# The head of an MoE-plus-attention-pooling program: the first input transfer, the constants and the first batch's slots in another order

### What does this kernel compute?

```python
lap_x = yp_x[:, :, :-2] - 2.0 * y + yp_x[:, :, 2:]     # neighbours along the features
lap_y = yp_y[:, :-2, :] - 2.0 * y + yp_y[:, 2:, :]     # neighbours along the tokens
u = zX * lap_x + zY * lap_y + zR * y * (1.0 - y)       # zX, zY, zR: one number per batch
logits = u @ router_weight                             # 8 experts
top_vals, top_idx = jax.lax.top_k(logits, 2)
scores = jax.nn.softmax(top_vals)
gu = u @ gate_up_proj[e] + gate_up_proj_bias[e]        # for the token's two experts
down = act(gu) @ down_proj[e] + down_proj_bias[e]
x = x + sum(scores * down)
x = x + ffn(attention_pooling(x))
```

### What does the change do?

SyncE's first transfer is X of batch 0; the scales, the router's weights and raw_db follow it. ScalarE starts with an activation on one column of ones, which brings its table load ahead of the first wait for X; its wait for the scale steps moves behind `x_rounded(0)`. VectorE's memset of dn_bias and the two bias instructions become `biases`, placed in step 0 behind `x_low(1)`; the diagonal is written first and counts as the first of `matrix_ready`; the late constants and the five other matrices become `constants_late`, behind `x_low(0)`. TensorE starts when the diagonal is there; it waits for the other matrices in step 0 ahead of the group, and for the router's weights in the first routing. In step 1 the routing of batch 0 stands ahead of the group instead of behind it, ScalarE's `transposed(0)` ahead of `weights_rounded(1)`, and `slots_of(0)` ahead of the pair addition instead of behind it.

```diff
 @block.sync
+            sp.dma_start(X[:, 0:TB, 0:H], x_v[0]).then_inc(x_loaded[0], 16)
             for i, z in enumerate((zx, zy, zr)):
...
-            load_x(0)
             load_x(1)
 @block.scalar
                 if after is not None:
                     x_rounded(*after)
+                if n == 1:
+                    transposed(*last)
                 weights_rounded(n)
-                if last is not None:
+                if n >= 2:
                     transposed(*last)
...
+            a.wait_ge(pool_const, 2)
+            a.activation(warm[:], ones_b[:, 0:1], ACT.Copy)
+            x_rounded(0, 0, 0)
             a.wait_ge(z_step, N_Z)
-            x_rounded(0, 0, 0)
             flow_begun(0, 0, 0)
 @block.tensor
                 if n >= 1:
                     u_transposed(n - 1)
+                if n == 1:
+                    route(0)
                 wait_count(pe, u_ready, n)
+                if n == 0:
+                    pe.wait_ge(matrix_ready, 3)
                 for g in range(2):
...
-                if n >= 1:
+                if n >= 2:
                     route(n - 1)
                 if n == 1:
                     ranks(0)
...
                 pe.wait_ge(uT_ready, 2 * n + 2)
+                if n == 0:
+                    pe.wait_ge(router_loaded, 16)
...
-            pe.wait_ge(matrix_ready, 3)
-            pe.wait_ge(router_loaded, 16)
+            pe.wait_ge(matrix_ready, 1)
 @block.vector
-            dve.memset(dn_bias[:].rearrange("p e h -> p (e h)").bitcast(F32), 0.0).then_inc(bias_cleared, 1)
             dve.memset(ones2[:].bitcast(F32), 0.0).then_inc(z_step, 1)
-            dve.wait_ge(z_loaded, 48)
...
             dve.tensor_copy(token_f[:], token_i[:]).then_inc(z_step, 1)
+            dve.wait_ge(pool_const, N_CONST_A)
+            dve.tensor_copy(diff[:, SELF], ident[:]).then_inc(matrix_ready, 1)
+            dve.wait_ge(z_loaded, 48)
...
+            def constants_late():
+                dve.wait_ge(z_step, N_Z)
+                dve.memset(pad_row[:, TOKEN:TOKEN + 1], NOWHERE)
+                dve.memset(follow[:, :, 0:1], 0.0)
+                dve.tensor_copy(base_b[0:1], base_i[0:1])
+                dve.tensor_copy(base_f[:], base_i[:, :, 0]).then_inc(matrix_ready, 1)
+                dve.wait_ge(diff_step, DIFF_STEPS)
+                dve.tensor_copy(diff[:, 0:5], diff_f).then_inc(matrix_ready, 1)
+
+            def biases():
+                dve.memset(dn_bias[:].rearrange("p e h -> p (e h)").bitcast(F32), 0.0).then_inc(bias_cleared, 1)
+                dve.wait_ge(bias_loaded, 16 * BIAS_DMAS)
+                dve.tensor_copy(flat_db[:, 0, :], raw_db[:]).then_inc(bias_step, 1)
...
                 if n + 1 < B:
                     x_low(n + 1)
+                if n == 0:
+                    biases()
                 if n == 1:
                     split(0)
                     best_two(0)
+                    slots_of(0)
...
-                if n == 1:
-                    slots_of(0)
                 if n >= 2:
                     split(n - 1)
...
             x_low(0)
+            constants_late()
             straight(B, 2, step_a)
```

More of the change, by code:

```diff
@@ L176, in adaln_ffn_kernel @@
                 ones_b = sb("ones_b", [P, P], BF16)
+                warm = sb("warm", [P, 1])
                 zs = sb("zs", [P, 5, B])
@@ L1129, in _ @@
         def _(dve):
-            dve.memset(dn_bias[:].rearrange("p e h -> p (e h)").bitcast(F32), 0.0).then_inc(bias_cleared, 1)
             dve.memset(ones2[:].bitcast(F32), 0.0).then_inc(z_step, 1)
-            dve.wait_ge(z_loaded, 48)
-            dve.tensor_scalar(zs[:, ZRN, :], zs[:, ZR, :], -1.0, None, ALU.mult).then_inc(z_step, 1)
-            dve.scalar_tensor_tensor(out=zs[:, SLOPE, :], in0=zs[:, ZX, :], scalar=-2.0, in1=zs[:, ZR, :],
-                                     op0=ALU.mult, op1=ALU.add).then_inc(z_step, 1)
             dve.memset(flow[:, :, :, CHOICE:W], 0.0).then_inc(z_step, 1)
@@ L1145, in _ @@
             dve.tensor_copy(token_f[:], token_i[:]).then_inc(z_step, 1)
+            dve.wait_ge(pool_const, N_CONST_A)
+            dve.tensor_copy(diff[:, SELF], ident[:]).then_inc(matrix_ready, 1)
+            dve.wait_ge(z_loaded, 48)
+            dve.tensor_scalar(zs[:, ZRN, :], zs[:, ZR, :], -1.0, None, ALU.mult).then_inc(z_step, 1)
+            dve.scalar_tensor_tensor(out=zs[:, SLOPE, :], in0=zs[:, ZX, :], scalar=-2.0, in1=zs[:, ZR, :],
+                                     op0=ALU.mult, op1=ALU.add).then_inc(z_step, 1)
@@ L1146, in _ @@
             dve.wait_ge(z_step, 10)
             dve.memset(ones2[0:2].bitcast(F32), 1.0).then_inc(z_step, 1)
[L1148 to L1154, removed]
@@ L1155, in _ @@
-            dve.wait_ge(pool_const, N_CONST_A)
-            dve.tensor_copy(diff[:, SELF], ident[:]).then_inc(matrix_ready, 1)
-            dve.wait_ge(bias_loaded, 16 * BIAS_DMAS)
-            dve.tensor_copy(flat_db[:, 0, :], raw_db[:]).then_inc(bias_step, 1)
-            dve.wait_ge(bias_step, 1)
-            dve.tensor_tensor(flat_db[:, 1, :], raw_db[:], flat_db[:, 0, :].bitcast(F32),
-                              ALU.subtract).then_inc(bias_step, 1)
+            def constants_late():
[6 more added lines that the diff above has]
+                dve.tensor_copy(diff[:, 0:5], diff_f).then_inc(matrix_ready, 1)
@@ L1165, in x_low @@
+            def biases():
+                dve.memset(dn_bias[:].rearrange("p e h -> p (e h)").bitcast(F32), 0.0).then_inc(bias_cleared, 1)
+                dve.wait_ge(bias_loaded, 16 * BIAS_DMAS)
+                dve.tensor_copy(flat_db[:, 0, :], raw_db[:]).then_inc(bias_step, 1)
+                dve.wait_ge(bias_step, 1)
+                dve.tensor_tensor(flat_db[:, 1, :], raw_db[:], flat_db[:, 0, :].bitcast(F32),
+                                  ALU.subtract).then_inc(bias_step, 1)
             def x_low(n):
```

### What did one profiled run look like?

The page is one execution under the profiler, slowest core; times in us unless marked ns, Lnnn a source line. Parts: engine busy times, 40 slices in busy tenths (PEclk is TensorE's granted clock), DMA queues, the critical chain, the costliest instruction groups (busy, mean ns, idle before and its releaser), DMA issues. The chain is left out here.

```text
span 449.8 us, 8322 instructions
## 1 busy us (share of the span) xinstructions
PE 366.1 (81%) x2222; PEld 303.9 (68%) x2222; DVE 342.5 (76%) x845; ACT 211.7 (47%) x364; POOL 169.8 (38%) x186
## 2 busy tenths in 40 slices
PE   0969787758899899999999999994398947987872
PEld 0858676746777788788888888883245536886761
DVE  5688899967777887788877877873799465778882
ACT  3725444312434344444434444342356456799971
POOL 5026777777734433245433333335100032031121
PEclk9969899658999999999999999999589959799975
DMA  6996622256644333233332322110998100036355
GB/s 197 369 315 208 248 102 90 98 172 205 200 140 122 98 97 94 80 108 102 97 97 85 105 87 91 44 49 16 382 355 301 39 0 0 1 48 93 49 78 109
DMA packets 41325, 58.13 MB, mean 129 GB/s; under 512 B 6462, under 2 KB 30914, under 8 KB 41154
## 3 DMA queue, kind: packets, MB, share of 16 engines
q1 hardware_dynamic: 31106, 36.62, 25.7%
q0 software_dynamic: 10176, 20.98, 15.8%
HBM read 31.15 MB, written 27.34 MB: 130 GB/s over the span
## 5 line engine op out<-in xcount | busy, mean ns | idle before, releaser
L594 POOL DMA_INDIRECT y_rows<-outs,slot_dst x71 | 72.4, 1019 | 117.5 <-ACT outs L688 104.7
L574 POOL DMA_INDIRECT regions<-flow,slots x64 | 69.1, 1080 | 42.9 <-DVE slots L1260 25.1
L910 PE MATMUL gu_banks<-gu_hi,rowT_hi 128*128 x142 | 60.0, 422 | 1.9 <-DVE rowT_lo L1330 1.9
L910 PE MATMUL gu_banks<-gu_hi,rowT_lo 128*128 x142 | 56.6, 399 | 0.0
L910 PE MATMUL gu_banks<-gu_lo,rowT_hi 128*128 x142 | 56.6, 398 | 0.0
L1342 DVE TENSOR_TENSOR gu_sum<-gu_banks,gu_bias 128x512 f32<-128x512 f32 x71 | 48.7, 687 | 9.3 <-issue 5.3
L1330 DVE TENSOR_TENSOR rowT_lo<-bank,rowT_hi 128x512 fp32r<-128x512 f32 (+1 forms) x37 | 24.8, 670 | 30.8 <-ACT rowT_hi L670 30.8
L675 ACT ACTIVATE gelu<-gu_sum 128x512 f32<-128x512 f32 (+1 forms) x37 | 22.8, 615 | 50.8 <-DVE gu_sum L1350 49.7
L680 ACT ACTIVATE actT_hi<-bank 128x512 fp32r<-128x512 f32 (+1 forms) x37 | 21.5, 581 | 42.7 <-PE bank L940 42.7
L910 PE MATMUL bank<-dn_hi,actT_hi 128*128 x142 | 41.1, 289 | 0.0
L910 PE MATMUL bank<-dn_hi,actT_lo 128*128 x142 | 40.0, 282 | 0.0
(11 more groups left out here) (313 smaller groups left out, 962.8 us busy)
## 6 DMA issues: line engine op xcount, KB each, us to landing
rows<-regions SPq DMA_DIRECT2D x71, 136.0 KB, 2.1
picks<-y_rows SPq DMA_DIRECT2D x16, 512.0 KB, 7.2
X<-in_x SPq DMA_DIRECT2D x8, 512.0 KB, 8.4
gu_lo<-in_L_ffn_gate_up_proj SPq DMA_DIRECT2D x8, 512.0 KB, 7.9
out<-X SPq DMA_DIRECT2D x7, 512.0 KB, 7.0
out<-ffn_sum POOLq DMA_DIRECT2D x7, 512.0 KB, 5.6
dn_lo<-in_L_ffn_down_proj SPq DMA_DIRECT2D x8, 256.0 KB, 8.7
gu_bias<-_L_ffn_gate_up_proj_bias SPq DMA_DIRECT2D x1, 2048.0 KB, 10.2
```

What stands on the lines that cost most here:

```text
L574: pool.indirect_dma_start(out=regions, out_offset=bass.IndirectOffsetOnAxis(ap=slots[:, n, c, t:t + 1], axis=0), in_=flow[:, n % FS, t, :] ...
L594: pool.indirect_dma_start(out=y_rows, out_offset=bass.IndirectOffsetOnAxis(ap=slot_dst[:, m:m + 1], axis=0), in_=outs[:, m % UNROLL, :], i ...
L910: mm = pe.matmul(acc, left[:, cols], right[:, ds(expert), part, :].rearrange("p e f -> p (e f)"), start=(not begun and part == 0 and left ...
```

### How long did it take before?

| | us |
|---|---|
| median of 3 runs | 450.09 |
| lowest, highest | 449.05, 450.28 |
| the profiled execution | 451.54 |
| its span, first to last instruction | 449.8 |
| TensorE busy | 366.1 (81%) |
| VectorE busy | 342.5 (76%) |
| ScalarE busy | 211.7 (47%) |
| GpSimd busy | 169.8 (38%) |

### Faster or slower?

New time over old: 0.9933, so faster.

The changed kernel takes **446.97 us** (median of 6 runs, 446.6 to 448.3) against 449.92 for the kernel before (6 runs beside it, 448.95 to 451.34). The ratio is 0.9933, with a 95% interval of 0.9911 to 0.9954: about 2.95 us, between 2.1 and 4.0. The forecast was 444.8 in a range of 443.3 to 447.0, so it holds in sign and, at its very edge, in size; 5.3 us were forecast.

What follows compares the result with a forecast made beforehand. The head was taken as bound by VectorE's row up to the addresses, hanging on batches 0 and 1's slots; 4.6 + 0.7 = 5.3 us off the median of 450.09 gave 444.8, range 443.3 to 447.0.

Steps and rivals of the forecast that it cites:

- The structure: Head up to the expert blocks: VectorE's row to the addresses ends it; an untouched chain of 356.7 us follows.
- 4.6 + 0.7: End of the head: 4.6 us earlier from batch 1's slots plus 0.7 more on VectorE, together 5.3 us.
- the slack of 0.74: Batch 7's flow tile: GpSimd finishes 0.74 us before VectorE wants it, which caps VectorE's extra gain.
- VectorE's 1.34: Batch 4's flow tile: VectorE gains up to 1.34 us if ScalarE's wait for batch 0's landing goes.
- X first: Start of the head: X lands at 4.4 instead of 6.8, TensorE starts at 7.35, 3.5 us earlier.
- Constants in step 0: Step 0: the other five matrices cost nothing, the biases 0.4 us; both additions end at 15.8.
- Slots ahead: Step 1: batch 0's slots at 23.9 instead of 29.42; VectorE's second addition ends at 26.3, 4.3 us earlier.
- The stall ahead of the routing: Step 1: TensorE waits 0.9 us for ScalarE's copies before batch 0's routing.
- To those slots: From step 1 to batch 1's slots: between 3.7 and 5.05 us earlier, 4.6 taken.
- the 4.3 of the second addition: Step 1: VectorE ends its second addition at 26.3 instead of 30.6, 4.3 us earlier.
- Half level in one group: Rival, step 1: the stall halves TensorE's level in the second group, adding 1.9 us; 446.7 us; chance 0.11.
- The gain is hidden: Rival: batch 0's scatters land no earlier than 50.57, so step 4 starts as before; 450.1 us; chance 0.05.

Runs made afterwards that it cites:

- e3: Changed kernel with the three scales issued from ScalarE's queue instead of SyncE's; 449.43 us, ratio 0.9998 to the kernel before.
- e5: Changed kernel with VectorE's steps on the scales moved behind x_lo of batch 0; 448.99 us, ratio 0.9983 to the kernel before.
- e8: Changed kernel with X of batch 0 as SyncE's fourth transfer, behind the three scales; 448.70 us, ratio 0.9966 to the kernel before.
- e4: Changed kernel with the memset of dn_bias back ahead of VectorE's wait for the scales; 448.09 us, ratio 0.9934 to the kernel before.
- e7: Changed kernel with fourteen unread matmuls behind the rank matmuls of step 1; 448.18 us, ratio 0.9954 to the kernel before.
- e9: e7 with SyncE's 2 MB transfer of gu_bias waiting until batch 0's scatters have landed; 447.42 us, ratio 0.9935 to the kernel before.
- e10: e9 with five more unread matmuls in the stall ahead of batch 0's routing in step 1; 446.80 us, ratio 0.9932 to the kernel before.
- e12: e11 without the wait of the gu_bias transfer for batch 0's scatters; 444.84 us, ratio 0.9891 to the kernel before.
- e6: Changed kernel with both VectorE moves, the dn_bias memset of e4 and the scales' steps of e5; 446.65 us, ratio 0.9923 to the kernel before.
- e11: e10 with VectorE's scales' steps behind the first x_lo and the dn_bias clearing ahead of both; 444.24 us, ratio 0.9879 to the kernel before.

### Why was the prediction right in sign and near its edge in size?

- *The structure held.* The end of the head is VectorE's row up to the addresses, what follows is of one length in this pair (356.3 us for 356.7), and the gain there is that of batch 1 plus 0.7 that GpSimd's chain caps. The forecast was 4.6 + 0.7; measured at the addresses 2.8 + 0.7 = 3.50 (batch 7's flow tile is done at 78.14 instead of 80.94, and the slack of 0.74 is used up). VectorE's 1.34 came free as supposed, and 0.35 of it is given back at 78.17. That they came free hung on the 1.2 us between the eighth scatter and the transfer of gu_bias, which the prediction did not look at. (One instruction in the stretch of the earlier trace rows does show idle time, 0.18 us at 69.46; nothing hangs on it.)
- *X first: a term of the wrong size that stayed hidden.* The scales were to land at 5.2, at most 5.8. Behind the 512 KB of X they landed 4.61, 5.51 and 6.56, zR 4.2 us after its issue instead of 3.0. x_lo started at 7.03 (forecast 5.9, bounds to 6.5), TensorE at 8.52 (7.35). But e3, e5 and e8 started x_lo anywhere from 5.52 to 8.18, and the pair addition stayed within 0.16 us. The term is hidden, not harmless: TensorE's groups ended at 15.42 instead of 14.2, and by e4, where the second addition starts 0.11 us behind them, they alone would have held it to 15.5 (an estimate), 0.4 us ahead of where VectorE's row put it. (The sum 7.35 + 6.64 is 14.0; the end of the last matmul makes it 14.2.)
- *Constants in step 0: the step that failed.* "The other five matrices stay where they are, at 8.39 + 0.49, since GpSimd makes them … so that costs nothing." They came at 9.48, 1.09 later, since x_lo, moved ahead of them, holds up GpSimd while it makes them; and it was VectorE's row behind them, not TensorE's wish for them, that set step 0's end. With 0.37 us of idle before the clearing the row ended at 14.6 instead of 13.4, the second addition at 17.22 (15.94 + 1.28) instead of 15.8. Against 19.02 before that is 1.8 gained in place of 3.2: 1.4 us of the forecast's 5.3, of which 1.0 are the matrices (the multiply behind them starts at 9.89 instead of 8.9). e4 shows that it is this row: with the clearing taken out, the pair addition moves by 2.41 us, and the second addition by 0.97, up to where TensorE's group holds it.
- *Slots ahead: right.* From the second addition of batch 0 on, the logits, the slots and batch 1's second addition kept the forecast's distances within 0.2 us: that addition ends at 27.85 (26.57 + 1.28) in place of 26.3, the same 1.5 late. The stall ahead of the routing was 0.74 us (forecast 0.9).
- *To those slots: too high a choice between the bounds.* Between 3.7 (nothing more gained) and 5.05 (the idles gained too) I took 0.3 more than the 4.3 of the second addition. The level fell in the middle of the pair, the idles stayed (0.33 at 35.35), and the 2.76 us of the second addition became 2.5 at batch 1's slots and 2.8 at batch 7's flow tile, where 0.3 more were forecast. With the level kept (e7, e9, e10) batch 1's slots come 1.2 us earlier after its pair addition, which is the other bound.
- *The rivals.* "Half level in one group" did not happen in the profile of after, but in four of nine kernels with this order, at 1.18 us (forecast 1.9). So its 0.11 was too little for this order, whatever this profile shows. The Trainium skill (TensorE: Matmul & The Clock Gate, section "HAM oscillation — how this bites in real kernels") tells of a kernel that waited for data between groups of matmuls and began every group throttled again; its waits were several times as long as the stall of 0.74 us here, after which the level fell in some executions only, so no run here tests that case. "The gain is hidden" is the landing that e7 and e12 show: in after it was missed by the 1.2 us between the eighth scatter's issue and that of gu_bias. SyncE's transfers do come forward with ScalarE's work, as the prediction had it; that is just what lets gu_bias overtake the scatters in e12, and in e7, where the half level had also made the scatter 1.19 us later (38.64 for 37.45).

Of the 5.3 us forecast, then, 1.5 went in step 0 and 0.3 in the pair of batch 2, which leaves the 3.50 of the addresses. That is less than the 3.7 of the forecast's own lower bound, and the median moved by 2.95; the result lies inside the range by 0.03 us, and only because the range was drawn wide enough for "half level in one group" (446.7), which did not happen in this profile. The sign was understood; that the size still fits is luck.

### What carries over to other kernels?

When work is moved to an earlier place, ask not only what its engine had to do there, but what the other engines do at that time: x_lo went into the one stretch in which GpSimd was making the matrices, and of the 2.35 us that it had gained 1.09 were lost on the matrices. Before an input is brought forward, find the row of work on one engine that ends last and see whether the input starts it; here the clearing of a table inside that row was worth 0.97 us at batch 0's second addition (e4), X's place in the queue nothing (e8). Then look for the next engine in line: with the clearing gone it was TensorE, and the scales' steps, worthless before, brought 1.17 us more (e6). A large transfer with no hurry should wait for the small ones on which a buffer depends: one line brought a landing 6 us forward (e11 against e12), and the addresses 0.73.

### What was not expected of the hardware?

- Three transfers of 4 KB, issued 0.5 us apart behind one of 512 KB, land 0.9 to 1.05 us apart (4.61, 5.51, 6.56; zR 4.2 us after its issue), and sooner ahead of it (zR 3.0 us after issue in the earlier trace rows, 3.7 in e8).
- An indirect scatter issued 0.37 us behind the issue of a 2 MB transfer lands 9.6 and 9.1 us after its own issue (e7, e12), one whose 1.86 us of issue the transfer falls into 9.7 (before), one issued 1.2 us ahead of it 4.5 (the changed kernel), and one for which the transfer waits 3.2 (e9, e11).
- A single GpSimd instruction of 0.29 us (0.19 for one column) takes 1.23 to 1.45 us beside x_lo on VectorE.
- The same program up to 37 us (e7 and e9) had the half level in step 1 in one profiled execution and the full level in the other, 1.14 us apart at batch 1's pair addition. The two differed before that: by the matmuls' spacing the full level came at 11.8 in e7 and at 13.1 in e9.
